# Start-up loads, idle transposes, the s2 row as a product, epsilon on VectorE, scores head by head, and another order of the steps

### What is the reference?

```python
h = relu(layernorm(x));  x = x + gat(h, adj, w, a1, a2)            # layer 0: one head, softmax over leaky_relu(s1 + s2^T)
h = relu(layernorm(x));  x = x + attention(h, adj, Wq, Wk, Wv, Wo) # layer 1: 8 heads of 32
h = relu(layernorm(x));  x = x + gat8(h, adj, W, a)                # layer 2: 8 heads
h = relu(layernorm(x));  x = x + gated(h, adj, Wq, Wk, Wv, Wg, bg) # layer 3: 8 heads, gate

# layer 0
hidden = h @ w
s1 = hidden @ a1;  s2 = hidden @ a2
e = leaky_relu(s1 + s2.T, 0.1);  e = where(adj == 0, -1e9, e)
out = elu(softmax(e) @ hidden)
# layers 1 and 3
scores = where(adj, (q @ k.T) / sqrt(32), -inf)                    # (8 heads, 512, 512)
out = softmax(scores) @ v
```

### What was edited?

Six things are changed together.

- Loads: x of graph 1 goes ahead of both adjacencies, the second adjacency ahead of the weights of layer 1, and x comes in two DMAs of 256 KB for a graph where there were four of 128 KB.
- 26 transposes of the identity, whose result nobody reads, run on TensorE as soon as the identity is there.
- The s2 row: where four transposes of a broadcast column of `val` made it, after all four `v0`, it is a product of the broadcast column of weights with `ht` (two products, 128 x 128 by 512), and needs only `ht`. Three waits for `v_ready` are added where s2 had implied them.
- Epsilon is added on VectorE behind `bn_aggr`, where GpSimd added it ahead of the power.
- The scores go head by head: of each eight, both row blocks of head 0 first, then those of head 1, and so on, where the four heads of one row block went first.
- `TABLE`, `MOVERS`, `EDGES`, `LEAKS` and `DELAY` have new contents.

```diff
+WARM = 26
@@ TABLE, the first lines
-w0:0 ht:0.0 ht:0.1 v0:0.0 v0:0.1 v0:0.2 v0:0.3 stats:0 mask:0 s2:0 ht:1.0 ht:1.1 norm:0 stats:1 lk:0.0 v0:1.0 norm:1
-v0:1.1 e:0.0 lk:0.1 e:0.1 v0:1.2 mask:1 v0:1.3 tr:0.0 e:0.2 tr:0.1 s2:1 pv0:0.0 e:0.3 tr:0.2 pv0:0.1 lk:1.0 tr:0.3
...
+stats:0 w0:0 ht:0.0 ht:0.1 s2:0 v0:0.0 v0:0.1 norm:0 stats:1 ht:1.0 ht:1.1 v0:0.2 lk:0.0 mask:0 v0:1.0 norm:1 v0:1.1
+e:0.0 e:0.1 mask:1 tr:0.0 s2:1 v0:0.3 e:0.2 tr:0.1 v0:1.2 lk:1.0 e:0.3 pv0:0.0 tr:0.2 pv0:0.1 e:1.0 tr:0.3 elu:0.0
...
@@ MOVERS
-    1: "aaad",
-    2: "aadaadaaadaadadaddaadadadaadaaaa",
-    3: "adaaaaaaaaaadaaaaadaaaaaaaaaaddd",
-    6: "aaaadaaaaaaddaaaaaaaaaaaadaaaddd",
-    7: "adaddadaadaaddaaaadaaddaaaddddda",
+    1: "dddd",
+    2: "aaaddaaadaaaadadddaaaddadaddaaaa",
+    3: "adaaadaaaadadaaddaadaaaaaaaaaada",
+    6: "aaaadaaaadaaaadaaaaaaaaaaadadaad",
+    7: "daaadadaaaaaaaaadadaadaaadaadaa",
...
@@ unpack
-    return n // 16, (n // 4) % 4, n % 4
+    return n // 16, 2 * ((n // 8) % 2) + n % 2, (n % 8) // 2
@@ the loads on SP
-                for t in range(NT):
-                    sp.dma_start(x[g][:, t, :], x_in[g, P * t:P * t + P, :]).then_inc(x_loaded[g][t], 16)
+                for j in range(2):
+                    half = x_in[g, 2 * P * j:2 * P * (j + 1), :].rearrange("(t p) d -> p t d", p=P)
+                    sp.dma_start(x[g][:, 2 * j:2 * j + 2, :], half).then_inc(x_loaded[g][j], 16)
...
+            load_x(1)
             load_adj(0)
-            load_x(1)
+            load_adj(1)
             for name, src in (("q1", wq1), ("k1", wk1), ("v1", wv1)):
                 load_w(w_s[name][:, :, :], src, w_loaded[1])
-            load_adj(1)
@@ GpSimd, stats
-                    gp.tensor_scalar(vare[g][:, :], mv[g][:, :, 1], EPS, None, op0=ALU.add).then_inc(link_pool, 1)
-                    pool.wait_ge(link_pool, w.next_link())
@@ ScalarE, lk
+                    act.wait_ge(S["v_ready"], done("v_ready", ("v0", v, t)))
@@ VectorE, stats
-                    ins.then_inc(S["stats_ready"], 1)
+                    ins.then_inc(link_dve, 1)
+                    dve.wait_ge(link_dve, w.next_link())
+                    vec.tensor_scalar(vare[g][:, :], mv[g][:, :, 1], EPS, None, op0=ALU.add)\
+                        .then_inc(S["stats_ready"], 1)
@@ VectorE, e, behind the masked maximum
+                    dve.wait_ge(S["v_ready"], done("v_ready", ("v0", v, t)))
@@ TensorE
             pe.wait_ge(setup_pool, 2)
+            for _ in range(WARM):
+                nc.tensor.transpose(pout[:, 0:P], ident[:, :], ident[:, :])
...
                 if kind == "s2":
-                    pe.wait_ge(S["v_ready"], done("v_ready", ("v0", v, NT - 1)))
-                    for t in range(NT):
-                        last = nc.tensor.transpose(bank[:, P * t:P * t + P],
-                                                   val[g][:, t, D + 1:D + 2].broadcast_to([P, P]), ident[:, :])
+                    pe.wait_ge(w0_loaded, 16)
+                    pe.wait_ge(S["w0_ready"], done("w0_ready", ("w0", 0)))
+                    for c in range(DC):
+                        pe.wait_ge(S["ht_ready"], done("ht_ready", ("ht", v, c)))
+                        last = mm(bank[:, :], w0_s[:, c, D + 1:D + 2].broadcast_to([P, P]), hts[:, c, :],
+                                  start=c == 0, stop=c == DC - 1)
                     last.then_inc(S["s2_made"], 1)
...
@@ TensorE, pv0
+                    pe.wait_ge(S["v_ready"], done("v_ready", ("v0", v, NT - 1)))
```

More of the change, by code:

```diff
@@ L64 @@
 TABLE = """
-w0:0 ht:0.0 ht:0.1 v0:0.0 v0:0.1 v0:0.2 v0:0.3 stats:0 mask:0 s2:0 ht:1.0 ht:1.1 norm:0 stats:1 lk:0.0 v0:1.0 norm:1
-v0:1.1 e:0.0 lk:0.1 e:0.1 v0:1.2 mask:1 v0:1.3 tr:0.0 e:0.2 tr:0.1 s2:1 pv0:0.0 e:0.3 tr:0.2 pv0:0.1 lk:1.0 tr:0.3
-e:1.0 elu:0.0 e:1.1 pv0:0.2 pv0:0.3 elu2:0.0 tr:1.0 e:1.2 elu:0.1 elu2:0.1 stats:2 tr:1.1 pv0:1.0 tr:1.2 ad:0 norm:2
-pv0:1.1 pv0:1.2 ht:2.0 ht:2.1 qk:2.0.0 e:1.3 qk:2.0.1 vp:2.0 lk:1.1 maskt:0.0 elu:1.0 tr:1.3 elu2:1.0 pv0:1.3
-elu:1.1 sc:2.0 elu2:1.1 stats:3 vp:2.1 sc:2.1 tr:2.0 sc:2.2 wa:0 qk:2.1.0 sc:2.3 sc:2.4 tr:2.1 sc:2.5 tr:2.2
@@ L70 @@
[L70 to L94, removed]
@@ L95 @@
-sc:7.22 sc:7.23 ri:7.0 sc:7.24 tr:7.17 gate:6.1 tr:7.18 sc:7.25 tr:7.19 sc:7.26 tr:7.20 rb:7.0 tr:7.21 sc:7.27
-sc:7.28 tr:7.22 pv:7.1 no:7.0 sc:7.29 tr:7.23 tr:7.24 tr:7.25 sc:7.30 pv:7.2 sc:7.31 tr:7.26 tr:7.27 ri:7.1 tr:7.28
-tr:7.29 ga:7.0 tr:7.30 pv:7.3 tr:7.31 cn:7.0 ga:7.1 rb:7.1 no:7.1 cn:7.1 gate:7.0 gate:7.1
+stats:0 w0:0 ht:0.0 ht:0.1 s2:0 v0:0.0 v0:0.1 norm:0 stats:1 ht:1.0 ht:1.1 v0:0.2 lk:0.0 mask:0 v0:1.0 norm:1 v0:1.1
+e:0.0 e:0.1 mask:1 tr:0.0 s2:1 v0:0.3 e:0.2 tr:0.1 v0:1.2 lk:1.0 e:0.3 pv0:0.0 tr:0.2 pv0:0.1 e:1.0 tr:0.3 elu:0.0
@@ new lines @@
+e:1.1 pv0:0.2 pv0:0.3 elu2:0.0 e:1.2 elu:0.1 v0:1.3 tr:1.0 elu2:0.1 stats:2 tr:1.1 pv0:1.0 pv0:1.1 ad:0 tr:1.2
+pv0:1.2 norm:2 ht:2.0 ht:2.1 qk:2.0.0 e:1.3 qk:2.0.1 elu:1.0 tr:1.3 elu2:1.0 pv0:1.3 elu:1.1 vp:2.0 elu2:1.1 vp:2.1
+sc:2.0 sc:2.1 sc:2.2 sc:2.3 stats:3 tr:2.0 qk:2.1.0 sc:2.4 sc:2.5 tr:2.1 tr:2.2 sc:2.6 sc:2.7 tr:2.3 sc:2.8 qk:2.1.1
+tr:2.4 sc:2.9 wa:0 tr:2.5 sc:2.10 tr:2.6 tr:2.7 sc:2.11 tr:2.8 sc:2.12 maskt:0.0 sc:2.13 tr:2.9 pv:2.0 sc:2.14
+lk:0.1 tr:2.10 sc:2.15 norm:3 tr:2.11 tr:2.12 sc:2.16 sc:2.17 ht:3.0 tr:2.13 tr:2.14 sc:2.18 sc:2.19 sc:2.20 ht:3.1
@@ new lines @@
+tr:2.15 sc:2.21 tr:2.16 sc:2.22 ri:2.0 qk:3.0.0 tr:2.17 sc:2.23 qk:3.0.1 tr:2.18 tr:2.19 lk:1.1 sc:2.24 sc:2.25
+rb:2.0 tr:2.20 sc:2.26 sc:2.27 pv:2.1 tr:2.21 sc:2.28 tr:2.22 tr:2.23 no:2.0 tr:2.24 sc:2.29 sc:3.0 tr:2.25 sc:2.30
+tr:2.26 pv:2.2 sc:2.31 tr:2.27 ri:2.1 bias:0 tr:2.28 tr:2.29 sc:3.1 sc:3.2 tr:2.30 tr:2.31 rb:2.1 sc:3.3 pv:2.3
+sc:3.4 no:2.1 sc:3.5 tr:3.0 sc:3.6 sc:3.7 tr:3.1 y:2.0 y:2.1 stats:4 tr:3.2 tr:3.3 sc:3.8 qk:3.1.0 qk:3.1.1 tr:3.4
+tr:3.5 sc:3.9 norm:4 sc:3.10 ht:4.0 tr:3.6 ht:4.1 sc:3.11 tr:3.7 rows:4 sc:3.12 vp:4.0 tr:3.8 cols:4 sc:3.13 sc:3.14
@@ new lines @@
+vp:4.1 sc:3.15 sc:3.16 tr:3.9 vp:3.0 xp:4 vp:3.1 xa:4.0 xa:4.1 xa:4.2 tr:3.10 xb:4.0 xa:4.3 xb:4.1 sc:3.17 tr:3.11
+xb:4.2 tr:3.12 pv:3.0 xb:4.3 maskt:0.1 sc:3.18 sc:3.19 tr:3.13 tr:3.14 bc:4.0 bc:4.1 tr:3.15 tr:3.16 ms:4.0 ms:4.1
+bc:4.2 ms:4.2 ms:4.3 pc:4.0 bc:4.3 sc:3.20 bc:4.4 pc:4.1 pc:4.2 sc:3.21 tr:3.17 pc:4.3 bc:4.5 pc:4.4 bc:4.6 bc:4.7
+pc:4.5 tr:3.18 maskt:1.0 ri:3.0 sc:3.22 pc:4.6 sc:3.23 sc:3.24 pc:4.7 tr:3.19 sc:3.25 sc:3.26 rb:3.0 tr:3.20 sc:3.27
+sc:3.28 tr:3.21 pv:3.1 no:3.0 z2:4 tr:3.22 tr:3.23 elu:4.0 tr:3.24 elu:4.1 sc:3.29 elu2:4.0 tr:3.25 elu2:4.1 pv:3.2
@@ new lines @@
+stats:6 tr:3.26 sc:3.30 sc:3.31 tr:3.27 tr:3.28 tr:3.29 lk:1.2 tr:3.30 norm:6 ri:3.1 ht:6.0 ht:6.1 tr:3.31 pv:3.3
+qk:6.0.0 qk:6.0.1 rb:3.1 lk:0.2 no:3.1 y:3.0 sc:6.0 sc:6.1 y:3.1 stats:5 sc:6.2 vp:6.0 lk:1.3 tr:6.0 sc:6.3 vp:6.1
+tr:6.1 norm:5 sc:6.4 sc:6.5 sc:6.6 ht:5.0 tr:6.2 ht:5.1 sc:6.7 tr:6.3 rows:5 vp:5.0 sc:6.8 tr:6.4 cols:5 sc:6.9
+sc:6.10 vp:5.1 sc:6.11 sc:6.12 tr:6.5 tr:6.6 tr:6.7 xp:5 maskt:1.1 xa:5.0 xa:5.1 xa:5.2 xa:5.3 xb:5.0 tr:6.8 xb:5.1
+xb:5.2 sc:6.13 xb:5.3 tr:6.9 pv:6.0 qk:6.1.0 tr:6.10 sc:6.14 sc:6.15 qk:6.1.1 tr:6.11 bc:5.0 ms:5.0 tr:6.12 bc:5.1
@@ new lines @@
+bc:5.2 ms:5.1 ms:5.2 ms:5.3 pc:5.0 ri:6.0 pc:5.1 bc:5.3 pc:5.2 bc:5.4 sc:6.16 bc:5.5 pc:5.3 pc:5.4 bc:5.6 sc:6.17
+bc:5.7 pc:5.5 tr:6.13 sc:6.18 sc:6.19 pc:5.6 sc:6.20 tr:6.14 sc:6.21 pc:5.7 tr:6.15 sc:6.22 sc:6.23 tr:6.16 sc:6.24
+pv:6.1 tr:6.17 tr:6.18 z2:5 tr:6.19 elu:5.0 elu:5.1 elu2:5.0 tr:6.20 elu2:5.1 tr:6.21 stats:7 tr:6.22 sc:6.25
+tr:6.23 sc:6.26 tr:6.24 norm:7 rb:6.0 sc:6.27 tr:6.25 sc:6.28 tr:6.26 ht:7.0 ht:7.1 sc:6.29 sc:6.30 qk:7.0.0
+qk:7.0.1 tr:6.27 no:6.0 vp:7.0 sc:6.31 tr:6.28 vp:7.1 tr:6.29 pv:6.2 tr:6.30 sc:7.0 sc:7.1 sc:7.2 tr:7.0 sc:7.3
@@ new lines @@
+ri:6.1 tr:7.1 sc:7.4 qk:7.1.0 sc:7.5 tr:7.2 sc:7.6 tr:6.31 sc:7.7 sc:7.8 tr:7.3 qk:7.1.1 tr:7.4 sc:7.9 sc:7.10
+tr:7.5 pv:6.3 rb:6.1 sc:7.11 tr:7.6 tr:7.7 no:6.1 sc:7.12 sc:7.13 sc:7.14 tr:7.8 tr:7.9 cn:6.0 cn:6.1 sc:7.15
+sc:7.16 lk:0.3 tr:7.10 sc:7.17 tr:7.11 gate:6.0 ri:7.0 tr:7.12 sc:7.18 tr:7.13 sc:7.19 rb:7.0 sc:7.20 tr:7.14 pv:7.0
+tr:7.15 sc:7.21 sc:7.22 tr:7.16 tr:7.17 sc:7.23 sc:7.24 sc:7.25 tr:7.18 tr:7.19 gate:6.1 tr:7.20 tr:7.21 sc:7.26
+sc:7.27 pv:7.1 sc:7.28 tr:7.22 tr:7.23 no:7.0 tr:7.24 tr:7.25 sc:7.29 sc:7.30 sc:7.31 tr:7.26 tr:7.27 ga:7.0 ri:7.1
@@ L98 @@
+tr:7.28 tr:7.29 rb:7.1 cn:7.0 pv:7.2 tr:7.30 pv:7.3 tr:7.31 no:7.1 ga:7.1 cn:7.1 gate:7.0 gate:7.1
 """
@@ L109 @@
     0: "aaaa",
-    1: "aaad",
-    2: "aadaadaaadaadadaddaadadadaadaaaa",
-    3: "adaaaaaaaaaadaaaaadaaaaaaaaaaddd",
-    6: "aaaadaaaaaaddaaaaaaaaaaaadaaaddd",
-    7: "adaddadaadaaddaaaadaaddaaaddddda",
-}
-EDGES = {4: "dadddada", 5: "ddaddada"}
-LEAKS = {0: "aadd", 1: "addd"}
+    1: "dddd",
+    2: "aaaddaaadaaaadadddaaaddadaddaaaa",
+    3: "adaaadaaaadadaaddaadaaaaaaaaaada",
+    6: "aaaadaaaadaaaadaaaaaaaaaaadadaad",
+    7: "daaadadaaaaaaaaaadadaadaaadaadaa",
+}
+EDGES = {4: "daadddda", 5: "ddaddada"}
+LEAKS = {0: "addd", 1: "addd"}
 DELAY = {
[16 rows of a table removed]
[16 rows of a table added]
```

(6 more changed lines are left out.)

### Where does the old version spend its time?

One profiled execution on the slowest core, in us unless ns is written; L12 is line 12 of the kernel. 1 busy time (PEld: TensorE's weight loads), 2 busy tenths in 40 slices (PEclk: granted clock), 3 DMA queues, 4 the chain that ended last, 5 costly groups with the idle time before them and its releaser, 6 DMA issues.

```text
span 323.3 us, 7443 instructions; the slowest of 8 cores (318.1 to 323.3 us)
## 1 busy us (share of the span) xinstructions
PE 294.1 (91%) x2652; PEld 224.3 (69%) x2652; DVE 251.9 (78%) x618; ACT 225.9 (70%) x534; POOL 64.4 (20%) x120
## 2 busy tenths in 40 slices
PE   0979998899999999999879998999968999999993
PEld 0848867567777587898655866689846667788672
DVE  2377966899887779989795688899977569978834
ACT  1248843799997779849883199956886759878611
POOL 1120010600000115348510104607831000000000
PEclk9989999999999999999999999999995999999999
DMA  7991005353350181000000800063000170800101
GB/s 134 272 284 58 2 1 131 66 131 67 77 120 2 29 188 47 2 3 4 2 2 0 195 1 0 3 132 68 4 0 0 30 168 14 183 2 32 35 2 65
DMA packets 14954, 20.68 MB, mean 64 GB/s; under 512 B 2371, under 2 KB 7750, under 8 KB 14918
## 3 DMA queue, kind: packets, MB, share of 16 engines
q1 hardware_dynamic: 14918, 20.20, 26.4%
HBM read 6.56 MB, written 1.05 MB: 24 GB/s over the span
## 4 chain that ended last, share of the span: by engine, by line
PE 65%; POOL 9%; SPq 7%; DMA 6%; ACT 4%; DVE 4%; issue 4%; POOLq 0%; DVEq 0%; ACTq 0%
PE ptrans L1077 16%; PE pmisc L1040 8%; PE pscore L1070 8%; PE pout L1103 7%; SPq L486 6%; PE pmisc L1084 4%; PE pmisc L1154 4%; PE pmisc L1032 3%; DMA x<-in_x 3%; DMA stack<-split 3%; POOL diff L585 2%; PE pmisc L1145 2%; PE pmisc L1004 2%; POOL vx L592 2%; POOL vx L590 2%
## 5 line engine op out<-in xcount | busy, mean ns | idle before, releaser
L695 ACT ACTIVATE probs<-probs,shift 128x512 f32<-128x512 f32 x128 | 91.7, 720 | 6.0 <-DVE shift L827 5.8
L827 DVE CUSTOM_DVE_ANT_0 probs<-pscore,mask 128x512 f32<-128x512 f32 x128 | 84.3, 685 | 14.6 <-issue 11.6
L1077 PE MATMUL ptrans<-ident,probs 128*128 128x128 f32 x544 | 79.3, 280 | 8.7 <-ACT probs_t L704 6.2
L1077 PEld LDWEIGHTS ptrans<-ident,probs 128*128 128x128 f32 x544 | 63.4, 143 | 28.2 <-issue 13.0
L704 ACT ACTIVATE probs_t<-ptrans 128x512 f32<-128x512 f32 x89 | 51.1, 595 | 15.3 <-PE ptrans L1077 14.9
L1070 PE MATMUL pscore<-stack 96*128 96x512 f32 x128 | 55.6, 477 | 2.6 <-DMA stack<-split 1.9
L425 DVE COPY probs_t<-ptrans 128x512 f32<-128x512 f32 x39 | 26.5, 687 | 8.8 <-PE ptrans L1077 8.6
L1103 PE MATMUL pout<-probs_t,val 128*32 128x256 f32 x512 | 30.9, 382 | 0.1
L1070 PEld LDWEIGHTS pscore<-stack 96*128 96x128 f32 x128 | 22.6, 192 | 8.8 <-DMA stack<-split 3.6
L897 DVE SCALAR_TENSOR_TENSOR edges<-pscore,steep_sj,edge_t 128x512 bf16<-128x512 f32 x40 | 27.0, 741 | 1.3 <-issue 0.6
L528 POOL TENSOR_SCALAR vare<-mv 128x4 f32<-128x4 f32 x8 | 2.6, 326 | 125.4 <-DVE mv L773 125.4
(11 more groups left out here) (137 smaller groups left out, 469.8 us busy)
## 6 DMA issues: line engine op xcount, KB each, us to landing
stack<-split SPq DMA_DIRECT2D x96, 128.0 KB, 2.4
probs_t<-in_adj SPq DMA_DIRECT2D x2, 1024.0 KB, 10.7
x<-in_x SPq DMA_DIRECT2D x8, 128.0 KB, 5.8
result<-hn SPq DMA_DIRECT2D x4, 256.0 KB, 2.1
w_v<-in_wv SPq DMA_DIRECT2D x2, 256.0 KB, 8.4
w_qk<-in_wg SPq DMA_DIRECT2D x1, 512.0 KB, 3.9
ot<-in_w0t SPq DMA_DIRECT2D x1, 256.0 KB, 4.3
w_s<-in_w SPq DMA_DIRECT2D x1, 256.0 KB, 5.3
```

Of the source, the lines that this page charges most:

```text
L695: sc.activation(buf[:, :], buf[:, :], ACT.Exp, scale=-1.0, bias=shift[g][:, step[2]:step[2] + 1], accum_out=sums[g][:, b, t, head:head + 1 ...
L827: vec.tensor_tensor_reduce(out=probs[turn(step, SCORES) % RING][:, :], in0=pscore[turn(step, SCORE_BANKS) % 3][:, :], in1=mask[g][:, t, :] ...
L1077: last = nc.tensor.transpose(dst[:, P * c:P * c + P], src[:, P * c:P * c + P], ident[:, :])
```

### How long did it take before?

| | |
|---|---|
| time, median of 3 runs | 324.67 us (324.39 to 325.09) |
| the profiled execution | 325.08 us |
| its span on the slowest core (2) | 323.3 us |
| spans of the 8 cores | 318.1 to 323.3 us |
| granted TensorE clock by core | 0.982 to 1.000 |
| busy: PE, DVE, ACT, POOL | 294.1, 251.9, 225.9, 64.4 us |

### What happened to the run time?

New time over old: 0.9841, so faster.

| | before | after |
|---|---|---|
| time, median of 4 runs | 324.53 us (323.38 to 325.09) | 319.74 us (319.45 to 320.20) |
| ratio of after to before | | 0.9841, 95% interval 0.9809 to 0.9873 |
| the profiled execution, its span | 325.08, 323.3 us | 319.95, 318.1 us |
| spans of the 8 cores | 318.1 to 323.3 us | 316.3 to 318.1 us |
| granted TensorE clock by core | 0.982 to 1.000 | 0.990 to 0.997 |

What follows compares the result with a forecast made beforehand. The prediction took TensorE as the bound, busy 294.1 of 323.3 us. Its terms, 3 + 2.5 - 2.6 + 1 + 0.5 = 4.4 us off 324.7, gave 320.3 us, with a range of 315.0 to 326.0.

Steps and rivals of the forecast that it cites:

- earlier x of graph 1: Start-up: loading x of graph 1 ahead of the adjacencies lets TensorE's transposes start sooner; counted as 3 us gained.
- the 5 us: Start-up: TensorE's transposes of graph 1, held until 19.8 us, can start some 5 us earlier; not all comes through.
- The discount for the adjacency that lands later: Layer 0: the first adjacency lands an estimated 1 to 2 us later, and the scores wait for its mask.
- The idle transposes: Start-up: they fill an 8.5 us wait of TensorE and remove slow running on both graphs; 2.5 us counted.
- a slow running for graph 1: Sixteen records of v0 took 5.41 us against 3.46 us later: 1.9 us, and as much for graph 0.
- The s2 product: s2 row: 1.85 us where transposes took 0.53 us; 1.3 us more for each graph, 2.6 us in all.
- The 1 us that it was to give back by an earlier start of VectorE: s2 row: the product lets VectorE start earlier, taken as worth 1 us.
- Head by head: Scores: need one head's stack where the first four scores needed four; 0.5 us counted as gained.
- The new list: Order of the remaining steps: may win or lose a microsecond or two; no change counted.
- the low clock between 200 and 250 us: Granted clock of 0.94 there costs about 3 us of TensorE; no change counted.
- The strongest way to a slower time: Long score stretches: ScalarE and VectorE fall behind, TensorE runs short, clock falls again; about 328 us; slower by over 0.2%: 0.18.

### Why was the prediction right, and where its terms were wrong?

The forecast was 320.3 us and the measured time is 319.74 us. Its direction, its time and its main idea, an earlier x of graph 1, held. That the sum came within 0.6 us is in part luck: several of its terms were off by 1 us or more, and they cancelled.

The main cause: the change takes waits for DMAs away from TensorE. The sequence of the loads is the larger part. With the loads of before put back into the changed kernel, it took 324.38 us, 4.6 us more and as much as the kernel before, and on the slowest core everything from the s2 product of graph 1 to the queries of layer 1 ran 4.99 us late. The order of the scores, head by head, is the other: with the new loads alone the old kernel gains 2.4 us (ratio 0.9926), with head by head alone 2.3 us (ratio 0.9928).

These two add up to 4.7 us, near the 4.8 us of the whole (5.2 us by its ratio), but the parts do not simply add. The changed kernel with the old list of steps has both, and the idle transposes, the s2 product and epsilon besides, and it gains 3.6 us (321.32 against 324.92 us; the interval of its ratio is 1.5% wide). And put back alone, the loads cost 4.6 us and scores by row block 13.9 us. So the other parts hold gains and costs that nearly cancel, and what each is worth depends on the rest.

- The earlier x of graph 1 was put at 3 us, of 5 us by which TensorE's transposes of it could start sooner. By itself on the old code it is 2.4 us, and in the changed kernel it holds 4.6 us, so the term is too small there. The step that failed is the 5 us: it took x for the only thing that these transposes wait for. With the loads alone they start at 16.65 to 18.95 us on the eight cores, where it was 18.68 to 19.77 us, and TensorE has no idle time ahead of them, because it is still at the slow products of graph 0. In the changed kernel it is through with these earlier, and the transposes start at 13.7 to 16.3 us; with the loads of before put back there, TensorE is idle for 1.05 to 4.03 us ahead of them and the granted clock falls on all cores. The discount for the adjacency that lands later had another reason: on the old list VectorE does wait 2.94 us for it, with the norm of graph 1 behind the mask, but no wait of TensorE comes of that. On the one queue of loads, x of graph 1 landed 10.16 us after its issue behind the adjacency of 1 MB, at 14.84 us, and ahead of it it was in use at 9.85 us (the first half) and 10.76 us (the last). The Trainium skill, "DMA: Bandwidth & Descriptors", section "Queues, rings and completion order", says that on each DMA engine descriptors are consumed in ring order; by that rule, the trace agrees.
- The idle transposes were put at 2.5 us, 1.9 us of it a slow running for graph 1, read from 5.41 us for sixteen records of its hidden on the slowest core. Taken out of the changed kernel they cost 1.1 to 1.4 us, and nothing of it is graph 1: twelve records take 2.88 us on all eight cores with them and without them. The 5.41 us were a fall of the granted clock, to 0.92 in the mean of 8 to 30 us, on three cores of the kernel before, and the earlier x alone takes it away (3.73 to 4.08 us on all eight). For graph 0 the mechanism is right: the s2 product, 1.88 us at full speed, took up to 3.75 us at the start without the idle transposes. But only on three of eight cores does it run at full speed with them (1.95 us); on the others it takes 2.63 to 3.29 us. TensorE was idle again for up to 1.5 us behind them and then ran tiny products, and the clock was granted in full or not from core to core; the core with the longest idle time was one of the three, so what decides it stays open. The Trainium skill, "TensorE: Matmul & The Clock Gate", section "What's actually happening", says that "the default state is throttled, and activity releases the throttle"; that agrees with the doubled length at the start.
- The s2 product was put at 1.85 us against the 0.53 us of the transposes that it replaces. It took 1.88 us (1.72 in the chain) for graph 1 as forecast, and 1.95 to 3.29 us for graph 0, where it is the first large work at a clock that may be low. The 1 us that it was to give back by an earlier start of VectorE was not measured alone.
- Head by head was put at 0.5 us, and this was the term furthest off by its share: 2.3 us alone. It was priced by waits that "total only little"; the matmuls of the scores have 1.9 us of waits for the stacks. Their weight loads stand on their own line with 3.6 us more in the same wait, and the summary of the line has both, 5.6 us in seven waits.
- The new list was counted as zero, with the low clock between 200 and 250 us as it was. It is worth 1.1 to 1.6 us (321.32 us with the old list in the changed kernel), and the low clock there, 0.94, became 1.00 on all cores. Between 230 and 255 us it falls on 3 to 7 of 8 cores in each of the four kernels with the old list, and on no core in the four with the new list. TensorE is busy 20.0 to 20.9 of these 25 us on the old list and 21.4 to 22.9 on the new one, but within the kernel before a core busy for 20.34 us had 1.00 and one busy for 20.36 us had 0.93, so this busy time alone does not tell them apart. What keeps the clock up was not taken apart.
- The strongest way to a slower time, a list that lets TensorE run short of work, did not come, though it does exist: with scores by row block on the new list the kernel takes 333.6 us, TensorE waits 20.1 us for stacks on the slowest core, and the granted clock of the cores is 0.970 to 0.992, against 0.990 to 0.997 in the changed kernel.

Not measured alone: the s2 product, epsilon, and x in two DMAs for a graph. The single changes have intervals of 0.25% on each side, 0.8 us, so their sum does not say that the rest is worth exactly zero.

### What carries over to other kernels?

Order the loads on a queue by when their consumers are needed and by size: 512 KB of x behind 1 MB of adjacency landed 10.16 us after its issue here. What an earlier load is worth depends on when the engine that bounds the kernel is free for it: 2.4 us where TensorE was still at the work of the other graph, 4.6 us where it was through with it. So follow a wait to the bounding engine before it is given a price: VectorE waited 2.94 us for the adjacency and TensorE did not notice. Where a consumer needs pieces that arrive one after another, let it use up one piece before it asks for the next. Read the waits of weight loads together with those of matmuls. And compare the slowest core with the other seven before you read a slow stretch as a property of the kernel: the 5.41 us were seen on three cores of eight.

### What did the runs show of the hardware that was not expected?

- The granted clock of the profile reads 1.00 in the first stretches, although there the same product takes twice as long as later: without the idle transposes the product of four records at 11.41 us took 3.75 us and the same at 20.97 us took 1.88 us, and the clock is 1.00 from 0 to 30 us on that core. There the length of equal instructions shows the slow running, and the row does not.
- The 26 idle transposes took 4.38 to 5.50 us, 168 to 212 ns each, where the chain has four like them in 0.44 us, 110 ns each. The core with the longest, 5.50 us, was one of the three whose next products ran at full speed.
- With eight cores at 92 to 93% TensorE busy the mean granted clock stayed at 0.990 to 0.997; falls to the lower level, for some microseconds on some cores, took from it. The spans of the cores lie 5.2 us apart before and 1.8 us after, and the slowest core sets the time.
- A wait of TensorE costs more than its length where the clock falls behind it. With the loads of before in the changed kernel TensorE waited 3.81 us on the slowest core, and its next twenty records took 6.03 us where they take 4.17 us in the changed kernel, with a granted clock of 0.53 from 20 to 22 us.
